# A scan's exponents in row tiles, with select, decay product and state product on GpSimd

**Trace summary.** One profiled execution on the slowest core, in us unless ns is written; L12 is line 12 of the kernel. 1 busy time (PEld: TensorE's weight loads), 2 busy tenths in 40 slices (PEclk: granted clock), 3 DMA queues, 4 the chain that ended last, 5 costly groups with the idle time before them and its releaser, 6 DMA issues.

```text
span 3981.4 us, 72079 instructions; the slowest of 8 cores (3961.7 to 3981.4 us)
## 1 busy us (share of the span) xinstructions
PE 3382.6 (85%) x21034; PEld 1465.4 (37%) x21034; DVE 2426.5 (61%) x3777; ACT 2161.3 (54%) x2743; POOL 532.6 (13%) x888
## 2 busy tenths in 40 slices
PE   3367989989989976767788989999999999999987
PEld 2223444444444542322233333333333333333333
DVE  5578686686776844666766666554555554534554
ACT  3346575575665721012243646668677677778831
POOL 0001121111111111022121211111110111000010
PEclk9589999999999998989999999999999999999989
DMA  5486334343433315545555555544544544554444
GB/s 141 149 279 195 106 91 122 112 103 105 113 108 105 81 46 168 182 153 162 172 175 175 176 185 147 191 137 164 180 169 172 187 153 166 186 186 148 169 160 169
DMA packets 214895, 606.08 MB, mean 152 GB/s; under 512 B 32128, under 2 KB 55808, under 8 KB 199552
## 3 DMA queue, kind: packets, MB, share of 16 engines
q1 hardware_dynamic: 167408, 441.67, 33.6%
q0 software_dynamic: 28688, 84.31, 7.5%
q10 hardware_dynamic: 18432, 75.51, 6.1%
HBM read 514.24 MB, written 119.01 MB: 159 GB/s over the span
## 4 chain that ended last, share of the span: by engine, by line
PE 39%; DVE 9%; issue 6%; DMA 4%; ACT 3%; DVEq 0%; POOL 0%; ACTq 0%; SPq 0%; POOLq 0%
PE pA L1757 6%; PE pT L1687 5%; PE pB L1763 5%; PE pT L1683 4%; PE pT L1670 4%; PE pEF L1732 4%; PE pT L1693 3%; PE pT L1700 3%; PE pCD L1732 2%; PE pT L1677 2%; DVE den L2016 1%; DVE xrF L1964 1%; ACT pt L1848 1%; DVE t L1929 1%; DVE ogF L1989 1%
## 5 line engine op out<-in xcount | busy, mean ns | idle before, releaser
L1848 ACT ACTIVATE pt<-pEF,ebias 128x1024 bf16<-128x1024 f32 x576 | 615.2, 1068 | 656.5 <-PE pEF L1732 510.1
L1848 ACT ACTIVATE pt<-pCD,ebias 128x1024 bf16<-128x1024 f32 (+1 forms) x576 | 584.5, 1015 | 0.0
L1757 PE MATMUL pA<-pt,vb 128*64 128x512 bf16 (+3 forms) x2304 | 434.6, 375 | 30.3 <-POOL pt L1581 24.3
L1763 PE MATMUL pB<-pt,ones 128*64 128x512 bf16 (+3 forms) x2304 | 418.2, 364 | 0.0
L1042 DVE SCALAR_TENSOR_TENSOR acc<-xs,convw_sb,acc 128x512 f32<-128x512 bf16 x384 | 326.4, 850 | 38.0 <-ACT acc L955 7.3
L1683 PE MATMUL pT<-xkF,wsm 128*128 128x512 bf16 x1024 | 266.6, 404 | 62.9 <-DVE xrF L1964 32.6
L761 PE MATMUL pB<-xnb,winm 128*128 128x512 bf16 x1088 | 261.5, 384 | 46.4 <-ACT sz L1004 38.7
L1670 PE MATMUL pT<-xn,wsm 128*128 128x512 bf16 x1024 | 261.3, 384 | 40.7 <-DVE t L1929 34.5
L761 PE MATMUL pA<-xnb,winm 128*128 128x512 bf16 x1088 | 265.7, 388 | 30.2 <-DMA xnb<-xn_h 19.6
L1693 PE MATMUL pT<-wbg,kactF 128*128 128x512 bf16 x1024 | 253.1, 385 | 42.5 <-DVE ogF L1989 32.3
L1687 PE MATMUL pT<-wbg,xrF 128*128 128x512 bf16 x1024 | 250.8, 382 | 19.0 <-ACT xn2F L1800 14.2
(11 more groups left out here) (184 smaller groups left out, 5750.3 us busy)
## 6 DMA issues: line engine op xcount, KB each, us to landing
winm<-winb_h SPq DMA_DIRECT2D x238, 256.0 KB, 2.8
xa<-x SPq DMA_DIRECT2D x96, 512.0 KB, 7.8
xb<-x SPq DMA_DIRECT2D x96, 512.0 KB, 8.2
wsm<-wkb_h SPq DMA_DIRECT2D x128, 256.0 KB, 6.8
wbg<-wrb_h SPq DMA_DIRECT2D x32, 1024.0 KB, 6.7
wbg<-wfb_h SPq DMA_DIRECT2D x32, 1024.0 KB, 5.4
x<-xb POOLq DMA_DIRECT2D x64, 512.0 KB, 3.2
wsm<-wqkb_h SPq DMA_DIRECT2D x128, 256.0 KB, 2.9
```

The costliest lines, as they stand in the source:

```text
L1757: e.matmul(c.pb["A"][64 * half:64 * half + 64, off:512], c.vb[:, slot + kt * 128 + 64 * half:slot + kt * 128 + 64 * half + 64], c.pt[:, pt ...
L1763: ins = e.matmul(c.pb["B"][64 * half:64 * half + 64, off:512], c.ones64, c.pt[:, pt + half * 512:pt + half * 512 + 512 - off], start=(kt = ...
L1848: c.f.exp.up(e.activation(out, banks, AF.Exp, bias=c.ebias[:, 1:2], scale=0.125))
```

**Timings so far.**

| | us |
|---|---|
| median of 3 runs (lowest, highest) | 3991.17 (3985.0, 4234.69) |
| the profiled execution, its own time | 3982.96 |
| span of its slowest core (lowest of the eight) | 3981.4 (3961.7) |

**Computes.**

```python
zxbcdt = jnp.einsum('bld,df->blf', x, in_proj_w)
z, xBC, dt = jnp.split(zxbcdt, [D_INNER, D_INNER + CONV_DIM], axis=-1)
xBC = silu(causal_conv4(xBC))                        # 2048 x + 128 B + 128 C channels
dt = jax.nn.softplus(dt + dt_bias); A = -jnp.exp(A_log)          # 32 heads of 64
def scan_fn(state, inp):
    dt_t, x_t, B_t, C_t = inp
    decay = jnp.exp(A[None, :] * dt_t)
    state = state * decay[:, :, None, None]
    state = state + (x_t * dt_t[:, :, None])[..., None] * B_t[:, None, None, :]
    y_t = jnp.einsum('bhpn,bn->bhp', state, C_t)
    return (state, y_t)
y = y + x_part * D
g = y * silu(z)
return (g * rsqrt(mean(g ** 2) + EPS) * norm_w) @ out_proj_w
```

**Patch.** The parts are stored as two separate halves of the tensor in memory and loaded four bodies at a time, laid out as left and right operands `dl` and `dr` of one matmul per chunk: 9 rows carry the exponent (3 parts of the key for each of 2 heads against ones, ones against 3 parts of the query), 31 rows carry a mask in steps of 4 positions, and the rest is zero. A chunk takes 64 rows, so two chunks stand one above the other in TensorE's rows. The remaining positions above the diagonal are set to zero by a select on GpSimd. GpSimd also takes x times the decay from VectorE, and keeps the state product, one body earlier in its list. VectorE's mask product stands once in every body. The constants and zeros of `dl` and `dr` are written at the start of the stage.

```diff
@@ -279,7 +276,9 @@
         if j >= 11 and j % 4 == 3:
             g = j // 4 - 2
             e.wait_ge(c.z0.part.sem, 6 * g + 6)
-            e.dma_start(c.part_h[g], c.parts[:, (g % 2) * 768:(g % 2 + 1) * 768]).then_inc(s["part%d" % (g % 2)], 16)
+            e.dma_start(c.part_h[g].rearrange("a p t -> p a t"),
+                        c.parts[:, (g % 2) * 768:(g % 2 + 1) * 768].rearrange("p (a t) -> p a t", a=2)
+                        ).then_inc(s["part%d" % (g % 2)], 16)
             e.wait_ge(c.z0.tab.sem, g + 1)
             e.dma_start(c.tab_h[g], c.tab0[:, (g % 2) * 384:(g % 2 + 1) * 384]).then_inc(s["tab%d" % (g % 2)], 16)
     for b in range(2):
...
@@ -520,8 +518,8 @@
     c.winm = al("winm", [128, 6 * DM], BF16)
     c.xnb = al("xnb", [128, NCH * 512], BF16)
     c.tab = al("tab", [128, 2 * 384], F32)
-    c.partT = al("partT", [96, 2 * 512], BF16)
-    c.partS = al("partS", [96, 2 * 512], BF16)
+    c.dl = al("dl", [128, 2 * 1024], BF16)
+    c.dr = al("dr", [128, 2 * 2048], BF16)
     c.Gm = al("Gm", [128, 2 * 512], BF16)
     c.BT = al("BT", [128, 2 * 512], BF16)
     c.gd = al("gd", [128, 512], F32)
...
@@ -636,17 +634,27 @@
     b = m % 2
     if m >= 2:
         e.wait_ge(c.a.tY.sem, 16 * (m - 1))
-        e.wait_ge(c.a.D.sem, 16 * (m - 1))
         e.wait_ge(c.a.tmp.sem, 16 * (m - 1))
         e.wait_ge(c.a.Xt.sem, 16 * (m - 1))
     e.dma_start(c.tab[:, b * 384:(b + 1) * 384], c.tab_h[m]).then_inc(c.s["at"], 16)
-    for side, tile in ((0, c.partT), (1, c.partS)):
-        for r in range(3):
-            src = bass.AP(c.part_h.tensor, m * 128 * 768 + (3 * side + r) * 128,
-                          [[768, 32], [32 * 768, 4], [1, 128]])
-            dst = tile[32 * r:32 * r + 32, b * 512:(b + 1) * 512].rearrange(
-                "p (q t) -> p q t", q=4)
-            e.dma_start(dst, src).then_inc(c.s["at"], 16)
+
+
+def sp_a_parts(c, e, g):
+
+    m, hg, b = g // 4, g % 4, g % 2
+    if g >= 2:
+        e.wait_ge(c.a.D.sem, 4 * g - 4)
+    half = 128 * 384
+    for q in range(4):
+        rt, at = q // 2, b * 8 + q % 2 * 4
+        src = bass.AP(c.part_h.tensor, (2 * m + 1) * half + (q * 32 + 8 * hg) * 384,
+                      [[128, 6], [768, 4], [1, 128]])
+        e.dma_start(c.dl[64 * rt:64 * rt + 6, at * 128:(at + 4) * 128].rearrange(
+            "p (k t) -> p k t", k=4), src).then_inc(c.s["ad%d" % b], 16)
+        src = bass.AP(c.part_h.tensor, 2 * m * half + (q * 32 + 8 * hg) * 384,
+                      [[128, 3], [384, 8], [1, 128]])
+        e.dma_start(c.dr[64 * rt + 6:64 * rt + 9, at * 256:(at + 4) * 256].rearrange(
+            "p (h t) -> p h t", h=8), src).then_inc(c.s["ad%d" % b], 16)
 
 
...
@@ -679,11 +687,16 @@
         sp_a_weights0(c, e, i)
     sp_a_xn(c, e, 0)
     sp_a_tables(c, e, 0)
+    e.wait_ge(c.a.zero.sem, 4)
+    sp_a_parts(c, e, 0)
+    sp_a_parts(c, e, 1)
     for m in range(-1, NMEGA):
         if 1 <= m + 1 < NMEGA:
             sp_a_tables(c, e, m + 1)
         for c2 in range(16):
             n = 16 * m + c2 + 16
+            if m >= 0 and c2 % 4 == 0 and 4 * m + c2 // 4 + 1 in range(2, 4 * NMEGA):
+                sp_a_parts(c, e, 4 * m + c2 // 4 + 1)
             if n < NB and (m < 0 or c2 >= 2):
                 sp_a_weights(c, e, n)
...
@@ -704,30 +717,88 @@
         e.wait_ge(s["as%d" % b], 16 * 16)
 
 
+def pool_a_select(c, e, n, zero):
+
+    e.wait_ge(c.a.E.sem, n + 1)
+    M = v3(c.M[:, (n % 3) * 1024:(n % 3 + 1) * 1024], 8)
+    c.a.mk.up(e.affine_select(M, M, pattern=[[0, 8], [1, 128]], compare_op=ALU.is_ge, fill=zero, base=0,
+                              channel_multiplier=-1))
+
+
+def pool_a_Xt(c, e, k):
+
+    m, c2 = k // 16, k % 16
+    if c2 == 0:
+        e.wait_ge(c.s["at"], 16 * (m + 1))
+    e.wait_ge(c.a.U.sem, k + 1)
+    if k >= 16:
+        e.wait_ge(c.a.st.sem, 16 * (m - 1) + 4 * (c2 // 4) + 4)
+    U = bass.AP(c.U.tensor, c.U.offset + c2 * 128, [list(c.U.ap[0]), [2048, 4], [64, 2], [1, 64]])
+    Xt = bass.AP(c.Xt.tensor, c.Xt.offset + c2 * 128, [list(c.Xt.ap[0]), [2048, 4], [64, 2], [1, 64]])
+    dec = bass.AP(c.tab.tensor, c.tab.offset + (m % 2) * 384 + 128 + 2 * c2,
+                  [list(c.tab.ap[0]), [32, 4], [1, 2], [0, 64]])
+    c.a.Xt.up(e.tensor_mul(Xt, U, dec))
+
+
+def pool_a_tmp(c, e, i):
+
+    m, hg, q = i // 16, i // 4 % 4, i % 4
+    if i % 16 == 0:
+        e.wait_ge(c.s["at"], 16 * (m + 1))
+    if i >= 1:
+        e.wait_ge(c.a.S.sem, i)
+    c.a.tmp.up(e.tensor_mul(
+        v3(c.tmpS[:, (i % 2) * 512:(i % 2 + 1) * 512], 8, 64),
+        v3(c.Sst[:, hg * 512:(hg + 1) * 512], 8, 64),
+        colrep(c.tab, (m % 2) * 384 + 256 + q * 32 + hg * 8, 8)))
+
+
...
 def pool_a(c, e):
 
     s = c.s
     c.a.zero.up(e.memset(c.Sst, 0.0))
     c.a.zero.up(e.memset(c.Sstb, 0.0))
+    c.a.zero.up(e.memset(c.dl, 0.0))
+    c.a.zero.up(e.memset(c.dr, 0.0))
+    e.wait_ge(c.a.zero.sem, 4)
+    ones, low, neg = c.c_ones, c.c_mask01, c.c_maskb
+    for rt in range(2):
+        p0 = 64 * rt
+        e.dma_start(c.dl[p0 + 6:p0 + 9, :].rearrange("p (k t) -> p k t", t=128),
+                    bass.AP(ones.tensor, ones.offset, [[128, 3], [0, 16], [1, 128]])).then_inc(s["ac"], 16)
+        for hh in range(2):
+            e.dma_start(c.dr[p0 + 3 * hh:p0 + 3 * hh + 3, :].rearrange(
+                "p (k h t) -> p k h t", h=2, t=128)[:, :, hh, :],
+                bass.AP(ones.tensor, ones.offset, [[128, 3], [0, 16], [1, 128]])).then_inc(s["ac"], 16)
+        e.dma_start(c.dl[p0 + 32:p0 + 63, 0:128],
+                    bass.AP(low.tensor, low.offset + 4 * 128, [[4 * 128, 31], [1, 128]])).then_inc(s["am"], 16)
+        e.dma_start(c.dr[p0 + 32:p0 + 63, 0:128],
+                    bass.AP(neg.tensor, neg.offset + 4 * 128, [[4 * 128, 31], [1, 128]])).then_inc(s["am"], 16)
+    e.wait_ge(s["am"], 4 * 16)
+    for rt in range(2):
+        p0 = 64 * rt
+        for tile, n in ((c.dl, 16), (c.dr, 32)):
+            first = tile[p0 + 32:p0 + 64, 0:128]
+            c.a.zero.up(e.tensor_copy(v3(tile[p0 + 32:p0 + 64, 128:n * 128], n - 1), rep_mid(first, n - 1)))
...
         later += [(sem, dst[h][:, k:k + DM], src[h][:, k:k + DM]) for h in range(2) for k in range(0, 4096, DM)]
     later += [("wqkv", c.wqkb_h[j], c.wqk_l[j]) for j in range(16)]
-    e.wait_ge(c.a.zero.sem, 2)
-    for i in range(NB):
-        m, hg, q = i // 16, i // 4 % 4, i % 4
-        if i % 16 == 0:
-            e.wait_ge(s["at"], 112 * (m + 1))
-        if i >= 1:
-            e.wait_ge(c.a.S.sem, i)
-        if i >= 8 and i % 2 == 0 and (i - 8) // 2 < len(later):
-            sem, dst, src = later[(i - 8) // 2]
-            e.dma_start(dst, src).then_inc(s[sem], 16)
-        c.a.tmp.up(e.tensor_mul(
-            v3(c.tmpS[:, (i % 2) * 512:(i % 2 + 1) * 512], 8, 64),
-            v3(c.Sst[:, hg * 512:(hg + 1) * 512], 8, 64),
-            colrep(c.tab, (m % 2) * 384 + 256 + q * 32 + hg * 8, 8)))
+    e.wait_ge(c.a.zero.sem, 8)
+    zero = e.to_reg(0.0)
+    for b in range(-16, NB, 2):
+        for j in range(2):
+            if 0 <= b + 2 + j < NB:
+                pool_a_select(c, e, b + 2 + j, zero)
+            if 0 <= b + 14 + j < NB:
+                pool_a_Xt(c, e, b + 14 + j)
+            i = b + 6 + j
+            if 0 <= i < NB:
+                if i >= 8 and i % 2 == 0 and (i - 8) // 2 < len(later):
+                    sem, dst, src = later[(i - 8) // 2]
+                    e.dma_start(dst, src).then_inc(s[sem], 16)
+                pool_a_tmp(c, e, i)
     e.wait_ge(s["wffn"], 16 * 24)
     e.wait_ge(s["wqkv"], 16 * 32)
 
...
@@ -796,28 +867,20 @@
 
 def pe_a_D(c, e, n):
 
-
-    m, c2 = n // 16, n % 16
-    bb = (m % 2) * 512
-    e.wait_ge(c.s["at"], 112 * (m + 1))
+    c2, g = n % 16, n // 4
+    if n == 0:
+        e.wait_ge(c.s["ac"], 6 * 16)
+        e.wait_ge(c.a.zero.sem, 8)
+    if n % 4 == 0:
+        e.wait_ge(c.s["ad%d" % (g % 2)], 128 * (g // 2 + 1))
     if n >= 1:
         e.wait_ge(c.a.E.sem, n)
-    two = bass.AP(c.sel.tensor, c.sel.offset + 2 * c2, [list(c.sel.ap[0]), [1, 2], [0, 128]])
-    for i in range(2):
-        bank = c.pb["CD"][:, i * 512:(i + 1) * 512]
-        e.matmul(v3(bank, 4), c.idb, rep_mid(c.maskb, 4), start=True, stop=False,
-                 skip_group_check=True)
-        for j in range(2):
-            q = 2 * i + j
-            e.matmul(bank[:, j * 256:(j + 1) * 256], c.partS[:, bb + q * 128:bb + (q + 1) * 128],
-                     two, start=False, stop=False, skip_group_check=True)
-        for hh in range(2):
-            out = bass.AP(bank.tensor, bank.offset + hh * 128,
-                          [list(bank.ap[0]), [256, 2], [1, 128]])
-            ins = e.matmul(out, fbc(c.sel[:, 2 * c2 + hh:2 * c2 + hh + 1]),
-                           c.partT[:, bb + i * 256:bb + (i + 1) * 256].rearrange(
-                               "p (q t) -> p q t", q=2),
-                           start=False, stop=(hh == 1), skip_group_check=True)
+    for q in (0, 2, 1, 3):
```

(47 more changed lines are left out.)

**Forecast.** TensorE and VectorE were taken to limit the scan together. VectorE's lost work and waits against GpSimd collisions net 0 to 0.8 us less per body, likeliest 52 us over 128 bodies: 3940 us, range 3875 to 3995.

**After the run.** Change in run time: +3.2%.

| | before | changed |
|---|---|---|
| lowest time, us | 3985.0 | 4113.54 |
| ratio, with its 95% interval | 1 | 1.0318 (1.0288 to 1.0348) |
| span of the slowest core in the profile | 3981.4 | 4112.4 |
| first to last exponent matmul, slowest core | 294.6 to 1471.5 | 309.8 to 1599.8 |
| granted clock in the scan (330 to 1450 us) | 0.99 | 0.91 |

The change makes the kernel 3.2% slower, about 130 us. Nearly all of it lies up to the end of the scan: the first exponents come 15 us later, the scan from there to its last takes 1290 us instead of 1177, and what follows takes 2513 us instead of 2510. So the loss is 15 us at the start and 113 us in 128 bodies, 0.88 us each.

What follows compares the result with a forecast made beforehand.

Steps and rivals of the forecast that it cites:

- the price of the collisions: Scan: 2.5 us more GpSimd work per body collides with VectorE's operations, priced at 0.5 to 1.2 us of VectorE per body.
- the waits that were to shrink: Scan, VectorE: waits before mask product (0.5 us per body, to vanish) and state addition; together 0.4 to 0.9 us less.
- The exponents shrink from 1.2 us to 0.2 to 0.4 us per body: Scan, TensorE: four matmuls of 256 columns in two row tiles remain, taking 0.8 to 1.0 us off its chain per body.
- GpSimd takes about 1.4 us for the select and 1.1 for x times the decay: Scan, GpSimd: select 1.4, up to 1.8 us; x times the decay about 1.1; GpSimd from 1.2 to about 3.7 per body.
- The sum, 0 to 0.8 us less per body: Scan: VectorE's busy time and waits net 0 to 0.8 us less per body, likeliest 0.4; likeliest 52 us over 128 bodies.
- TensorE and VectorE limit together: Scan, 800 to 1200 us: TensorE busy 357 us, VectorE 299; 6.9 us per body where output projections don't run.
- The fills at the start cost a few us: Start of the scan: the fills may cost a few us; no other stage changes.
- The strongest way to end slower: Scan: state product queues behind select and x times decay, VectorE waits about 0.4 us more per body, 4040 us.

**Why the prediction was wrong.**

It forecast 3940 us (3875 to 3995) for a change that measured 3.2% slower; the kernel takes 4114 us against 3985. The main cause is GpSimd's added work: select and x times the decay, 2.2 us a body, run while VectorE convolves, and each convolution step (three a body) then takes 1326 ns instead of 850. Two operations of that size on a scratch tile that no one reads, added to the old kernel, stretch the steps to 1228 ns and cost 3.1% by themselves; VectorE is then 129 us busier in a scan that is 134 us longer. Per body the forecast was 0.4 us less. Measured were 0.88 us more: 0.64 of busy time on VectorE, and 0.25 in which it is idle. Two terms failed, the price of the collisions and the waits that were to shrink; the waits were further off.

- *The exponents shrink from 1.2 us to 0.2 to 0.4 us per body.* Right: 0.32 us with the row-tiled exponents and none of the added GpSimd work.
- *GpSimd takes about 1.4 us for the select and 1.1 for x times the decay.* Somewhat high for the select: 1.12 us; right for the other, 1.08 us.
- *The added GpSimd work costs VectorE 0.5 to 1.2 us per body.* This term was mis-sized. VectorE gave up 87 us and is 96 us busier, so 183 us were added; 22 of them fall before the scan, and the rest is 1.3 us per body. The prediction gives no working for its range. The convolution steps alone grew by 183 us, the mask product fell by 36 us, and smaller operations make up the difference. What the range missed is that the collisions aren't left to chance: the select waits for ScalarE's exponential and the convolution for ScalarE's next output, so in most pairs of bodies the convolution starts 1.1 us into a row of GpSimd operations, five in the pair looked at. Three steps then took 6.01 us (1.52, 3.53 and 0.75, with small gaps) instead of some 2.5. One collision was in the profile before, a mask product of 2.05 us instead of 0.68; one such collision more in each body, 1.4 us, is about what came.
- *VectorE's waits shrink by 0.4 to 0.9 us per body.* Wrong, and the larger miss: between the first and the last exponents VectorE is idle for 353 us instead of 322, 0.25 us per body more. The wait before the mask product did vanish, from 57 us to none between 330 and 1450 us, and came back before the convolution: waits for ScalarE's `acc` rose from 5 to 82 us. ScalarE's list has the exponential ahead of that output. Without the added GpSimd work it was 81 us too, and the idle time of the scan 329 us, so the removed wait was never a gain; the other 25 us came with the GpSimd work, and their cause stays open. The state addition's wait for TensorE, 43 us in that stretch over 118 bodies, is 39 over 103, no less per body.
- *The sum, 0 to 0.8 us less per body.* Its own terms run from 0.1 us more to 1.1 us less.
- *TensorE and VectorE limit together.* The 0.9 us saved on TensorE in each body don't show. With the row-tiled exponents and none of the added GpSimd work the kernel is 0.9% faster, not the 2.9% that 115 us would be, and VectorE is 41 us less busy in a scan that is 34 us shorter, since the mask product in its new place collides less; what TensorE's saving gave isn't told apart from that. Beside the added work nothing of it is left: with GpSimd's work alone the loss is 2.6% (one execution), with both 3.2%. The clock went down with it, 0.97 and 0.91 between 330 and 1450 us. Three times the exponent matmuls, which stream without use, brought 0.93 and 23 us back, but VectorE was 18 us less busy there, so the clock's part isn't shown.
- *The fills at the start cost a few us.* The first exponents come 15 us later. With the fills and none of the other GpSimd work it was 8 us, with the other work and no fills 5 us. The cause looks the same: GpSimd copies constants into the operands, and the first three convolution steps take 10.1 us instead of 2.5; x times the decay then meets VectorE in the prologue.
- *The strongest way to end slower: VectorE waits for a late state product, 4040 us.* The side was right, the mechanism not: waits for it come to 2.8 us in the whole scan. GpSimd isn't late; it stands in VectorE's way while it works.

The first three convolution steps of the kernel before:

```profile
223.12 2.46 DVE L1042 SCALAR_TENSOR_TENSOR acc<-bc,convw_sb,acc 128x512 f32<-128x512 bf16 x3
```

and on VectorE in the changed kernel's timeline:

```profile
224.90 3.97 DVE L1105 SCALAR_TENSOR_TENSOR acc<-bc,convw_sb,acc 128x512 f32<-128x512 bf16 x1
...
228.98 2.08 DVE L1105 SCALAR_TENSOR_TENSOR acc<-bc,convw_sb,acc 128x512 f32<-128x512 bf16 x1
...
231.17 3.79 DVE L1105 SCALAR_TENSOR_TENSOR acc<-bc,convw_sb,acc 128x512 f32<-128x512 bf16 x1
```

and GpSimd's fills beside them:

```profile
224.39 3.94 POOL L782 COPY dr<-dr 32x3968 bf16<-32x3968 bf16 x1
228.38 2.14 POOL L782 COPY dl<-dl 32x1920 bf16<-32x1920 bf16 x1
230.47 3.95 POOL L782 COPY dr<-dr 32x3968 bf16<-32x3968 bf16 x1
```

A step that meets nothing takes 0.75 us. Each of these ends some 0.5 us after the GpSimd operation that it met, as if it waited for the operation under way and the next step found the next one already there. It isn't always one for one: in the scan a step of 3.53 us went on until three GpSimd operations in a row were over.

**What to carry to other kernels.**

Before work goes from VectorE to GpSimd, look which VectorE operations read two tensors from SBUF, and whether the engine that releases the GpSimd operation also releases them: then count a large part of GpSimd's time against VectorE, here 183 us for 306 us more on GpSimd. An idle wait that a change removes is only gained if the engine's next wait isn't for the same producer. A saving on one of two engines that share the limit need not show: with 115 us less on TensorE and none of the added GpSimd work the kernel gained 35 us, no more than VectorE's own 41 us less.

**What the runs showed of the hardware.**

- VectorE steps that meet a row of GpSimd operations are held for about as long as the row lasts. Steps of 0.75 us took 3.97, 2.08 and 3.79 us beside GpSimd copies of 3.94, 2.14 and 3.95 us, though these touch only 32 partitions, and one took 3.53 us beside three operations of 1.05, 1.09 and 1.04 us. GpSimd's own operations were hardly longer in the changed kernel (select 1.12 us, least 1.09), but more so where they worked on the scratch tile (1.29 us).
- VectorE operations with one input in PSUM were not touched by more than twice the GpSimd work in the scan: 690, 684 and 682 ns against 691, 679 and 684.
- The granted clock fell though TensorE's work stayed: 0.95 instead of 0.99 between 330 and 1450 us with GpSimd work on a scratch tile added to the old kernel. In the changed kernel it was 0.91 on average, of 2.4 GHz, with part of the time at the 1.2 GHz level, and came with TensorE's waits for VectorE and ScalarE before its state read (5 us before, 118 us after, in the same stretch); the matmuls of the projection behind them averaged 441 ns instead of 385. The Trainium skill, TensorE: Matmul & The Clock Gate, section "What's actually happening", has it that activity is what releases the lower clock; that more streaming of the same matmuls raised the clock to 0.93 agrees.
